# Attention values divided without turning them, on GpSimd, with sums inverted through DRAM

**Trace summary.** The page is one execution under the profiler, slowest core; times in us unless marked ns, Lnnn a source line. Parts: engine busy times, 40 slices in busy tenths (PEclk is TensorE's granted clock), DMA queues, the critical chain, the costliest instruction groups (busy, mean ns, idle before and its releaser), DMA issues.

```text
span 475.9 us, 15147 instructions
## 1 busy us (share of the span) xinstructions
PE 424.3 (89%) x5006; PEld 175.7 (37%) x5006; DVE 405.0 (85%) x651; ACT 369.3 (78%) x814; POOL 314.4 (66%) x404
## 2 busy tenths in 40 slices
PE   2578988998999999999999899999999999999982
PEld 1243433433434343333433343434334344333331
DVE  5898999998898899888999889888989999999412
ACT  3787687888787878887878878887888888888870
POOL 5799594766677776766676667776677767633333
PEclk9985599999999999999999999999999999999996
DMA  7950513124141415141322414141415142320000
GB/s 207 269 176 2 156 56 115 57 68 134 60 135 54 127 33 155 45 150 49 113 86 68 132 55 133 45 131 35 155 45 155 47 128 76 90 59 13 13 12 22
DMA packets 69177, 43.60 MB, mean 92 GB/s; under 512 B 3731, under 2 KB 65686, under 8 KB 69142
## 3 DMA queue, kind: packets, MB, share of 16 engines
q1 hardware_dynamic: 68614, 42.88, 29.6%
q10 hardware_dynamic: 528, 0.26, 0.2%
HBM read 21.89 MB, written 17.30 MB: 82 GB/s over the span
## 4 chain that ended last, share of the span: by engine, by line
PE 55%; DVE 18%; ACT 11%; issue 9%; SPq 2%; DMA 2%; ACTq 1%; POOL 1%; DVEq 0%; POOLq 0%
PE ps_values L1078 17%; PE ps_cols L1047 16%; ACT probs L658 9%; DVE maxima L894 8%; PE ps_side L1103 5%; PE ps_side L1108 5%; PE ps_side L1148 4%; PE ps_side L1120 4%; PE ps_side L1142 2%; DVE inverse L904 2%; DVE largest L794 2%; PE ps_rows L1021 2%; DVE heads L910 2%; DMA xg<-in_L_attn_x 2%; DVE stats L760 1%
## 5 line engine op out<-in xcount | busy, mean ns | idle before, releaser
L894 DVE TENSOR_REDUCE maxima<-ps_rows 128x4 f16<-128x1024 f32 x256 | 308.6, 1227 | 26.0 <-PE ps_rows L1021 22.8
L658 ACT ACTIVATE probs<-ps_cols 128x512 f32<-128x512 f32 x512 | 278.3, 599 | 50.6 <-PE ps_cols L1047 48.2
L1078 PE MATMUL ps_values<-probs,v_pad 128*32 128x256 f32 x2048 | 163.8, 392 | 4.3 <-ACT valuesT L705 1.3
L1047 PE MATMUL ps_cols<-q_stack,k_stack 32*128 32x256 f16 x1024 | 135.7, 274 | 14.7 <-DVE maxima L894 5.0
L1021 PE MATMUL ps_rows<-k_stack,q_stack 32*128 32x256 f16 x1024 | 135.6, 281 | 1.7 <-DVE maxima L894 1.7
L565 POOL TENSOR_SCALAR x_magic<-x_magic 128x256 f32<-128x256 f32 x32 | 12.9, 404 | 104.4 <-DVE x_magic L943 55.4
L1047 PEld LDWEIGHTS ps_cols<-q_stack,k_stack 32*128 32x128 f16 x1024 | 41.6, 92 | 102.6 <-ACT probs L658 63.0
L1078 PEld LDWEIGHTS ps_values<-probs,v_pad 128*32 128x32 f32 x2048 | 41.2, 108 | 60.2 <-issue 59.4
L512 POOL TENSOR_TENSOR turned<-turned,table 128x512 f32<-128x512 f32 x32 | 40.8, 1274 | 6.2 <-ACT turned L676 5.8
L676 ACT ACTIVATE turned<-ps_side,bias_cols 128x256 f32<-128x256 f32 x64 | 30.2, 472 | 16.7 <-PE ps_side L1103 15.8
L1021 PEld LDWEIGHTS ps_rows<-k_stack,q_stack 32*128 32x128 f16 x1024 | 40.5, 93 | 5.9 <-issue 3.5
(11 more groups left out here) (104 smaller groups left out, 446.1 us busy)
## 6 DMA issues: line engine op xcount, KB each, us to landing
q_stack<-scratch_q SPq DMA_DIRECT2D x32, 256.0 KB, 3.3
k_stack<-scratch_k SPq DMA_DIRECT2D x32, 256.0 KB, 4.0
scratch_q<-parts SPq DMA_DIRECT2D x16, 256.0 KB, 2.5
scratch_k<-parts SPq DMA_DIRECT2D x16, 256.0 KB, 2.5
out<-result SPq DMA_DIRECT2D x32, 128.0 KB, 1.8
xc<-xnT SPq DMA_DIRECT2D x14, 256.0 KB, 2.4
scratch_q<-parts SPq DMA_DIRECT2D x16, 128.0 KB, 2.2
scratch_k<-parts SPq DMA_DIRECT2D x16, 128.0 KB, 2.2
```

The costliest lines, as they stand in the source:

```text
L658: nc.scalar.activation(probs[:, h % 8, :], ps_cols[:, h % 2, :], ACT.Exp, scale=SCALE)\
L894: v.tensor_reduce(to, ps_rows[u % 2][:], AX.X, ALU.max, negate=True).then_inc(rows_reduced, 1)
L1047: ins = mm(ps_cols[:, j, kt * SEQ:(kt + 1) * SEQ], k_stack[rows, buf, t, kt * P:(kt + 1) * P], q_stack[rows, buf, t, :], start=True, stop= ...
L1078: ins = mm(ps_values[32 * j:32 * j + 32, g * SEQ:(g + 1) * SEQ], v_pad[:, buf, kt, h, :], probs[:, h % 8, kt * SEQ:(kt + 1) * SEQ], start= ...
```

**Starting point.**

- time, median of 3 runs: 477.18 us (477.05 to 483.57)
- profiled execution: its time, its span: 477.68 us, 475.9 us
- PE, DVE, ACT, POOL busy: 424.3, 405.0, 369.3, 314.4 us
- mean granted clock of TensorE: 0.965
- row maxima on DVE, exponentials on ACT: mean of one: 1227 ns, 599 ns
- a transpose of the heads on PE, scaling of x on DVE: mean of one: 300 ns, 343 ns
- store of the result, from issue to landing: 1.8 us

**Reference program.**

```python
def quant_fp8(x):
    amax = jnp.max(jnp.abs(x)).astype(jnp.float32)
    scale = jnp.minimum(FP8_MAX / jnp.maximum(amax, 1e-12), FP8_MAX)
    x_fp8 = jnp.clip(x * scale, -FP8_MAX, FP8_MAX).astype(jnp.float8_e4m3fn)
    return (x_fp8, 1.0 / scale)

xn = _layernorm(x)
q, k, v = _rope(xn @ Wq.T + bq), _rope(xn @ Wk.T + bk), xn @ Wv.T + bv   # 16 heads of 8
attn = softmax(einsum('bhqd,bhkd->bhqk', q, k) / sqrt(8))
vals = einsum('bhqk,bhkd->bhqd', attn, v).transpose(0, 2, 1, 3).reshape(B, S, D)
acc = x_fp8 @ w_fp8.T                                  # quant_fp8(xn), quant_fp8(weight)
ffn = (acc * (x_scale * w_scale) + bias).astype(bfloat16)
return x + (vals @ Wo.T + bo) + ffn
```

**Modification.** Values stay with heads along the partitions. The sums are read out of the copied values by a transfer that spreads them over 128 partitions, inverted on VectorE, stored to DRAM and loaded back with each row repeated over 16 partitions. GpSimd multiplies values and factors in one product. The output weights are padded to two halves of 128 rows. GpSimd also scales and limits x; VectorE takes the exponent from the limited x. The side jobs get a new order: 4 and 6 of 8 slots, where it was 6 and 8. The rest of the diff, cut here, declares buffers and semaphores and pads the weights and the biases.

```diff
@@ -36,10 +36,8 @@
-EVEN = {1: ("turn_heads", -2), 2: ("out", -2), 3: ("k0", 4), 4: ("turn_maxima", 1), 5: ("turn_values", -1),
-        6: ("k1", 4)}
-ODD = {0: ("v0", 1), 1: ("turn_heads", -2), 2: ("out", -2), 3: ("v1", 1), 4: ("turn_maxima", 1),
-       5: ("turn_values", -1), 6: ("q0", 5), 7: ("q1", 5)}
+EVEN = {0: ("k0", 4), 2: ("k1", 4), 4: ("turn_maxima", 1), 6: ("out", -2)}
+ODD = {0: ("v0", 1), 1: ("v1", 1), 4: ("turn_maxima", 1), 5: ("q0", 5), 6: ("out", -2), 7: ("q1", 5)}
@@ -54,8 +52,8 @@
               (-1, 4): ("turn_maxima", 0), (-1, 5): ("v0", 0), (-1, 6): ("v1", 0), (0, 0): ("pair", 13),
-              (0, 1): ("pair", 14), (0, 2): ("q0", 4), (0, 3): ("q1", 4), (0, 5): ("k0", 4), (0, 7): ("pair", 15),
-              (1, 1): ("weight8", 0), (1, 2): ("largest_x", 0)}
+              (0, 1): ("pair", 14), (0, 2): ("q0", 4), (0, 3): ("q1", 4), (0, 5): ("k0", 4), (0, 6): ("k1", 4),
+              (0, 7): ("pair", 15), (1, 1): ("weight8", 0), (1, 2): ("largest_x", 0), (1, 3): ("v1", 2)}
...
@@ -424,6 +429,40 @@
+            def gather_sums(it, k):
+                if exists(it, k):
+                    sp.wait_ge(values_copied, batch(it, k) + 1)
+                    pass_wait(sp, sp_passed)
+                    if due(count := batch(it, k)):
+                        sp.wait_ge(sums_inverted, count)
+                        pass_wait(sp, sp_passed)
+                    sp.dma_start(sums[:], valuesT[HEAD:P:16, k % 2].rearrange("r (c w) -> r c w", w=32))\
+                      .then_inc(sums_gathered, 16)
+            def store_inverse(it, k):
+                if exists(it, k):
+                    sp.wait_ge(sums_inverted, batch(it, k) + 1)
+                    pass_wait(sp, sp_passed)
+                    if due(count := batch(it, k) * 16):
+                        sp.wait_ge(factor_loaded, count)
+                        pass_wait(sp, sp_passed)
+                    sp.dma_start(scratch_inverse.rearrange("r (c w) -> (r c) w", w=32), inverse[:])\
+                      .then_inc(inverse_stored, 16)
+            def load_factor(it, k):
+                if exists(it, k):
+                    sp.wait_ge(inverse_stored, (batch(it, k) + 1) * 16)
+                    pass_wait(sp, sp_passed)
+                    if due(count := batch(it, k)):
+                        sp.wait_ge(heads_ready, count)
+                        pass_wait(sp, sp_passed)
+                    src = scratch_inverse.rearrange("r (one w) -> r one w", one=1).to_broadcast([8, 16, 2 * SEQ])
+                    sp.dma_start(factor[:], src).then_inc(factor_loaded, 16)
             def store_result(it, k):
@@ -442,27 +481,40 @@
                 for k in range(0, UNROLL, 2):
+                    gather_sums(it, k - 2)
                     if not (isinstance(it, int) and batch(it, k) == 0):
...
                         load_shift(it, k)
-                    store_result(it, k - 3)
+                    store_inverse(it, k - 2)
+                    store_result(it, k - 4)
+                    load_factor(it, k - 2)
                     load_stacks(it, k + 2)
                     load_stacks(it, k + 3)
+                    gather_sums(it, k - 1)
                     if isinstance(it, int) and batch(it, k) == 0:
...
                         load_shift(it, k + 1)
-                    store_result(it, k - 2)
+                    store_inverse(it, k - 1)
+                    store_result(it, k - 3)
+                    load_factor(it, k - 1)
                 if isinstance(it, int) and it == 0:
...
             rounds(sp, body)
+            gather_sums(ROUNDS, -2)
+            store_inverse(ROUNDS, -2)
+            store_result(ROUNDS, -4)
+            load_factor(ROUNDS, -2)
+            gather_sums(ROUNDS, -1)
+            store_inverse(ROUNDS, -1)
+            load_factor(ROUNDS, -1)
             for k in (-3, -2, -1):
...
@@ -548,11 +602,30 @@
-                    if due(count := side("out", it, k - 1)):
+                    if due(count := side("out", it, k - 2)):
                         pool.wait_ge(side_read, count)
...
                     rows = xg[:, bass.ds(batch(it, k) * 2, 2), :]
-                    g.tensor_tensor(x_bias[:], rows, bias, ALU.add).then_inc(x_bias_ready, 1)
+                    g.tensor_tensor(x_bias[:, k % 2], rows, bias, ALU.add).then_inc(x_bias_ready, 1)
+            def scale_x8(it, k):
+                if not exists(it, k):
+                    return
+                n = batch(it, k) + 1
+                if isinstance(it, int) and n == 1:
+                    pool.wait_ge(scale_step, 5)
+                pool.wait_ge(pair_copied, EARLY_PAIRS)
+                if isinstance(it, int) and batch(it, k) == 2 * EARLY_PAIRS:
+                    pool.wait_ge(side_read, side("pair", 0, PAIRS - 1))
+                pass_wait(pool, pool_passed)
+                g.tensor_tensor(x8_scaled[:], xnT[:, bass.ds(batch(it, k) * SEQ, SEQ)],
+                                scale_x.to_broadcast([P, SEQ]), ALU.mult).then_inc(x8_scaled_ready, 1)
+                pool.wait_ge(x8_scaled_ready, n)
+                pass_wait(pool, pool_passed)
+                g.tensor_scalar(x8_clipped[:], x8_scaled[:], FP8_MAX, -FP8_MAX, ALU.min, ALU.max)\
+                 .then_inc(x8_clipped_ready, 1)
@@ -564,16 +637,23 @@
                  .then_inc(x8_magic_ready, 1)
-                g.tensor_scalar(x8_clipped[:], x8_scaled[:], FP8_MAX, -FP8_MAX, ALU.min, ALU.max)\
-                 .then_inc(x8_clipped_ready, 1)
                 pool.wait_ge(x8_magic_ready, n)
-                pool.wait_ge(x8_clipped_ready, n)
                 g.tensor_tensor(x8_sum[:], x8_clipped[:], x8_magic[:, 1, :], ALU.add).then_inc(x8_sum_ready, 1)
...
                 g.tensor_tensor(x8[:, k % 2, :], x8_sum[:], x8_magic[:, 1, :], ALU.subtract).then_inc(x8_ready, 1)
+            def scale_heads(it, k):
+                if exists(it, k):
+                    pool.wait_ge(factor_loaded, (batch(it, k) + 1) * 16)
+                    pool.wait_ge(values_copied, batch(it, k) + 1)
+                    if due(count := side("out", it, k - 1)):
+                        pool.wait_ge(side_written, count)
+                    g.tensor_tensor(headsT[:], valuesT[:, k % 2], factor[:], ALU.mult).then_inc(heads_ready, 1)
@@ -593,14 +673,20 @@
                             normalise(j)
-                    finish(it, k - 2)
+                    scale_heads(it, k - 2)
+                    scale_x8(it, k - 1)
+                    finish(it, k - 3)
+                    quantise(it, k - 1)
                     add_bias(it, k - 1)
-                    quantise(it, k - 1)
             rounds(pool, body)
+            scale_heads(ROUNDS, -2)
+            finish(ROUNDS, -3)
+            scale_x8(ROUNDS, -1)
             quantise(ROUNDS, -1)
+            add_bias(ROUNDS, -1)
             finish(ROUNDS, -2)
-            add_bias(ROUNDS, -1)
+            scale_heads(ROUNDS, -1)
             finish(ROUNDS, -1)
@@ -665,7 +751,7 @@
                     return
-                if name not in ("q0", "q1", "k0", "k1", "v0", "v1", "turn_maxima", "turn_heads") or not exists(it, j):
+                if name not in ("q0", "q1", "k0", "k1", "v0", "v1", "turn_maxima") or not exists(it, j):
                     return
@@ -679,11 +765,6 @@
                     ins = nc.scalar.copy(max_rows[:, j % 2, :], ps_side16[0:HEADS, 0:SEQ])
-                elif name == "turn_heads":
-                    if due(count := side("out", it, j - 1)):
-                        act.wait_ge(side_written, count)
-                    ins = nc.scalar.copy(headsT[:], ps_side[:, 0:SEQ])
                 else:
@@ -700,9 +781,9 @@
-                    if due(count := side("turn_values", it, k - 1)):
-                        act.wait_ge(side_written, count)
-                    nc.scalar.copy(valuesT[:], ps_values[:]).then_inc(values_copied, 1)
+                    if due(count := batch(it, k) - 1):
+                        act.wait_ge(heads_ready, count)
+                    nc.scalar.copy(valuesT[:, k % 2], ps_values[:]).then_inc(values_copied, 1)
...
@@ -896,20 +979,10 @@
                 j = k + ahead
-                if name not in ("turn_values", "out", "weight8", "largest_w", "largest_x") or not exists(it, j):
+                if name not in ("out", "weight8", "largest_w", "largest_x") or not exists(it, j):
                     return
                 dve.wait_ge(side_written, side(name, it, j))
-                if name == "turn_values":
-                    groups = ps_side[:].rearrange("p (h c) -> p h c", c=16)
-                    v.reciprocal(inverse[:], groups[:, :, 8]).then_inc(sums_inverted, 1)
-                    dve.wait_ge(sums_inverted, batch(it, j) + 1)
-                    if due(count := side("turn_heads", it, j - 1)):
-                        dve.wait_ge(side_written, count)
-                    factor = inverse[:].rearrange("p (h one) -> p h one", one=1).to_broadcast([P, 32, HEAD])
```

(92 more changed lines are left out.)

**Estimate beforehand.** No engine was taken as full; engines hand on steps, and the transfer queue was the danger. A net loss of 13 to 19 us, taken as 5 us, plus 2 us for the tail, gave 484 us, range 467 to 497.

**After the run.** The kernel now needs 2.0% more time.

The changed kernel takes 488.87 us (median of 4, 488.32 to 491.01) beside 477.30 us before; the ratio is 1.020 with a 95% interval of 1.012 to 1.029. The profiled execution took 491.01 us, its span is 489.1 us, which is 13.2 us longer than before; it was the longest of the four.

A forecast was written before the change was run, and what follows sets the result against it.

The forecast's parts named there:

- stall: TensorE waiting for the stack of keys behind the one transfer queue: 1.5 to 2 us per two batches, 0.8 to 1 us a batch.
- gain: Engine steps: two side jobs off TensorE at 0.35 us each, four more products, lighter VectorE; about 0.4 us less a batch.
- slack: Transfer queue: stack of keys lands at 213.4, TensorE scores with it at 214.1; 0.7 us to spare.
- tail: End of the execution: predicted to grow longer by 2 us.
- earlier start of the queue: Transfer queue: may hide part of the delay; if GpSimd's cut ends earlier and no stall forms, 466 us.
- the cut: Forecast sum: net loss of 13 to 19 us over 32 batches taken as 5 us, for delay possibly hidden.
- GpSimd was not the limit: GpSimd: its work grows from 9.2 to 11.2 us and fits into 13 us, though VectorE waits for its limiting.

**Why the prediction was right.**

The main cause of the loss is the single queue of transfers. The change puts a store of the inverted sums, a wait for its landing and a load of 256 KB of factors ahead of the loads of the q and k stacks, and TensorE waits for the stack of keys: 22.0 us in all, where it was 1.2 us. With the load of the factors and its wait moved behind the stacks, and nothing else touched (below: the stacks first), the kernel took 476.5 us instead of 488.9, as much as before the change (ratio 0.997, 0.994 to 1.001). With a like hold put alone into the kernel before, that took 504.2 us instead of 477.8. The prediction had named this stall, set a smaller gain on the engines against it, and forecast 484 us.

Point by point. ScalarE copies the values once per batch; a batch, numbered from 0, is timed from one such copy to the next. Stacks are loaded once per two batches, and TensorE waits for them in the even ones. All times of batches are from one profiled execution of each kernel.

- The slack was put at 0.7 us: the stack of keys issued at 209.47, landed 3.9 us later, used at 214.12. That 3.9 us is the median of two loads. The first of them, which TensorE needs there, lands after 3.3 us, the second after 4.5 us, so the slack was about 1.3 us.
- The gain was sized at 0.4 us a batch, for two side jobs less on TensorE and less work on VectorE. In the trace it is there, but smaller. From batch 4 to batch 24 a batch takes 12.87 us before (122.05 to 379.43, divided by 20) and 12.64 us with the stacks first (120.92 to 373.70): 0.23 us. Over the 31 batches between the first and the last copy that kernel gains 5.8 us (386.7 us where it was 392.5). Its tail gives 3.2 us of that back, and in the medians it is 1.3 us faster than the kernel before, within the noise. Which part of the gain was sized too large, no run shows.
- The stall was sized at 1.5 to 2 us per pair of batches. The changed kernel needs 401.5 us between the same two copies, 14.8 us more than with the stacks first. Over 14 even batches (2 to 28) that is 1.06 us each, so this term was too large as well; the slack is one reason. The odd batches agree to a few hundredths (12.53 us for batch 5 in both).
- That an earlier start of the queue could hide part of the delay was right. In nine of the 14 pairs of batches the stacks are issued as early behind the copy of the values as in the kernel before, to 0.13 us (9.85 us in both near 210 us of the execution): the queue gets to the end of the shift's loads, ahead of the new wait, 1.5 to 1.7 us earlier. What is left in these nine is a slower landing of the load that TensorE needs, 4.4 to 5.3 us instead of 3.1 to 3.7, with the factors' 256 KB issued just ahead of the stacks. They cost 5.2 us in all. In the other five the stacks are issued 0.6 to 2.3 us later than before, and they cost 9.6 us.
- The stall is uneven, and the prediction did not see that. Batches 6 and 28 alone cost 3.7 and 3.5 us over the kernel with the stacks first. In both the landing of the inverses was late (3.2 and 2.1 us, median 1.5), TensorE stood for about 2.5 us, and then ran at 1.2 GHz for 5 to 6 us. In the other even batches the stall is 0.2 to 1.2 us. The Trainium skill, in "TensorE: Matmul & The Clock Gate", section "HAM oscillation", says that a wait for a transfer can throttle TensorE again, so that the work behind the wait starts at the lower clock. The trace agrees: the granted clock is 0.50 from 140 to 146 us, during and behind a wait of 2.51 us that ended at 141.52.
- The tail was sized at 2 us and took 3.0 us: 16.4 us behind the last copy of the values, where it was 13.4. There the gather of the sums, the inversion, the store and the load stand in line: the gather is issued at 473.47, GpSimd's product starts at 481.49 us. With the stacks first it is still 16.6 us, so this cost belongs to the change itself.
- The sum: 5.8 us gained, 14.8 us of stalls, 3.0 us of tail and 1.2 us ahead of the first copy make 13.2 us, the difference of the spans. The medians differ less, by 11.6 us: the profiled execution took 491.0 us, the other three 488.3 to 489.0 and a fifth, not counted in the median, 485.7; whether the two long stalls come in each of them is not shown. The 1.2 us are not laid to the change, as with the stacks first the first copy comes 0.7 us earlier than in the kernel before.
- The prediction had worked out a net loss of 13 to 19 us, cut it to 5 us for the part that the queue's earlier start could hide, and added 2 us for the tail: 484 us. Measured, the net loss between the copies is 9.0 us. So the sum without the cut was too large, as gain and stall were oversized by 0.2 and by 0.3 to 0.5 us a batch, and the cut, whose size was not worked out, was too deep. That these errors left only 4.9 us is in part luck; the cause and the direction are not. The measured ratio, 1.020, lies on the border of the two outcomes that had the largest chances, within 2% (0.42) and slower by more (0.40).
- GpSimd was not the limit, as said. With the scaling of x given back to VectorE the kernel took 499.1 us, 10 us more. VectorE waited 2.3 us in all for the limited x in the changed kernel. It becomes a wait of 15.9 us when the factors arrive later still, as in the kernel that has the wait for the inverses ahead of the stacks and the load of the factors behind them.

The wait itself can't be dropped, only moved: the Trainium skill, in "DMA: Bandwidth & Descriptors", section "Two DMAs through the same engine are not ordered", says that a dependent transfer has to wait for the completion of the first before it is issued. No run here tried it without.

What stays open is how the stall divides between the wait for the landing and the 256 KB ahead of the stacks (with the wait alone ahead the kernel took 483.5 us, but that run also made VectorE wait), and why the queue runs later still with the scaling on VectorE.

**What to carry to other kernels.**

When a change adds transfers to a queue that issues in program order, look up which transfer behind them lands with the least time to spare, and subtract issue, landing and bytes from that slack; the busy time of the engines does not show it. Read the landing of the very load that is needed, as a median over several can hide it (3.3 and 4.5 us here, median 3.9). Then look whether the queue gets to the new wait earlier than before, which can hide part of it. A wait for a landing belongs behind the loads that others need soon, with the dependent load at the latest place where its reader still gets it in time. And price a stall of TensorE above its own length: the two waits of about 2.5 us came with half the clock for 5 to 6 us and cost 3.7 and 3.5 us.

**What was not expected of the hardware.**

The landing of one and the same 16 KB store varies from 1.4 to 3.2 us, with a median of 1.5 us. Of the 14 such stores that stand ahead of loads of the stacks, eleven landed in 1.4 to 1.5 us and three late, in 3.2, 1.8 and 2.1 us; the one of 3.2 and the one of 2.1 us came ahead of the two costliest stalls. With the load of the factors behind the stacks the stores at these two places landed about as late (3.0 and 2.0 us), and the two batches took 12.6 and 12.4 us instead of 16.3 and 15.9.

Waits of 2.51 and 2.44 us on TensorE came with a granted clock of 0.50, which lasted 5.3 and 6.0 us beyond the wait. The length of the wait alone does not decide it: in the kernel before with the hold put in, a wait of 1.72 us, which ended at 415.86, came with a granted clock of 0.50 (416 to 419 us), and one of 1.77 us, which ended at 362.43, did not (1.00 from 360 to 367 us).
